# Moving the first head's gate work behind its attention steps and levelling the experts over the heads

### Which function is being tuned?

```python
xn = layernorm(x)
# s: power attention, 8 key heads, 2 query heads on each, D = 128
q, k, v = xn @ Wq, xn @ Wk, xn @ Wv
logG = cumsum(log_sigmoid(6.906768 + xn @ Wg))
a = (q @ k.T / sqrt(128)) ** 2
a = where(causal, a * exp(logG[t] - logG[s]), 0)
y = (a @ v) / (sum(a) + 1e-6)
s = y @ Wc + bc
# ffn: 2 shared experts and 32 routed ones, 6 picked of 32 for a token
gate = top-6-of-4-groups(sigmoid(xn @ Wr.T + br)), normalised, times 2.5
ffn = sum over experts of gate[e] * (square(relu(xn @ W1[e].T)) @ W2[e].T)
      + square(relu(xn @ Ws1.T)) @ Ws2.T
x = x + s * silu(ffn)
```

### What does the change do?

- `FILLED`: head 0 as before; heads 1 to 7 hold four experts each, at places 0, 1, 2 and 4. Heads 1 and 2 lose one each, head 7 gains one, and three experts come behind the heads, `TAIL[2]` between them and the last output product.
- Head 0: on TensorE the turn of the gates moves from ahead of `scores(0, 4)` to behind `scores(0, 5)`, and the two pairs of dummy matmuls around it go; there are two more of them in the place behind `values(1, [1])`. On ScalarE the logarithm and exponential that give the first root move from ahead of `square(0, 2)` to ahead of `square(0, 4)`. On VectorE the gates' weights move behind `a_low(0, 3)`, the roots behind `a_low(0, 4)`, the copy of the gates behind `divide(0, 0)`.
- GpSimd: in every head from 1 on the weights of step 2 are split ahead of the second low sum, where they came behind it, the next mask and the output weights.

```diff
--- before.py
+++ after.py
@@ -37,7 +37,7 @@
 SLOTS = 5
 
 
-FILLED = (" xx x", "xxxxx", "xxxxx", "xxx x", "xxx x", "xxx x", "xxx x", "xxx  ")
+FILLED = (" xx x", "xxx x", "xxx x", "xxx x", "xxx x", "xxx x", "xxx x", "xxx x")
 
 
 def fills(h):
@@ -70,7 +70,7 @@
 MIX_G, MIX_V, MIX_U = range(3)
 CONSTS = 7
 LOG_TERMS = 3
-WARM_UP, WARM_TOKENS, WARM_SCORES, WARM_TURN, WARM_NORM = 13, 3, 3, 2, 14
+WARM_UP, WARM_TOKENS, WARM_SCORES, WARM_NORM = 13, 3, 5, 14
 AHEAD_W = 3
 
 COL_AT = {"bu": 0, "bv": 2, "bg1": 4, "bg2": 5, "conv0": 7, "conv1": 9, "conv2": 11, "conv_b": 13, "bc": 15}
@@ -113,7 +113,7 @@
 
 LAST_OUT = KC * (HKV - 1)
 USERS = ([("qk", turn) for turn in range(REP + 1)] + [user for h in range(HKV) for user in users(h)]
-         + [("z", TAIL[0]), ("out", LAST_OUT), ("z", TAIL[1]), ("out", LAST_OUT + 1)])
+         + [("z", TAIL[0]), ("out", LAST_OUT), ("z", TAIL[1]), ("z", TAIL[2]), ("out", LAST_OUT + 1)])
 USER = {user: n for n, user in enumerate(USERS)}
 
 BETWEEN = range(PIECE["e0", N0 - 1] + AHEAD_W + 1, PIECE["e1", AHEAD_W])
@@ -835,16 +835,15 @@
                 fill(f[1])
                 if h == 0:
                     values(1, [3])
-                    keep_warm_norm(WARM_TURN)
-                    wait_bank("turn", 0)
-                    turn_gates(0, weight0, bank("turn", 0))
-                    keep_warm_norm(WARM_TURN)
                 scores(h, 4)
                 if h:
                     output(h - 1, 0)
                 norm(h, 0)
                 weigh(h, 0)
                 scores(h, 5)
+                if h == 0:
+                    wait_bank("turn", 0)
+                    turn_gates(0, weight0, bank("turn", 0))
                 fill(f[2])
                 if h:
                     output(h - 1, 1)
@@ -861,6 +860,7 @@
             fill(TAIL[0])
             output(HKV - 1, 0)
             fill(TAIL[1])
+            fill(TAIL[2])
             output(HKV - 1, 1)
             out_first(N0 - 1)
             layernorm()
@@ -1034,11 +1034,6 @@
                 if h == 0:
                     v_high(1, [1])
                 square_first(f[0])
-                if h == 0:
-                    act.wait_ge(rt_scaled, 1)
-                    act.activation(masked[:, :, 0:E0], score[:, :, :], ACT.Ln).then_inc(rt_ln, 1)
-                    act.wait_ge(rt_ln, 1)
-                    act.activation(masked[:, :, 0:E0], masked[:, :, 0:E0], ACT.Exp, scale=-0.5).then_inc(rt_root, 1)
                 square(h, 2)
                 square(h, 3)
                 if h == 0:
@@ -1046,6 +1041,10 @@
                 square_first(f[1])
                 if h == 0:
                     v_high(1, [3])
+                    act.wait_ge(rt_scaled, 1)
+                    act.activation(masked[:, :, 0:E0], score[:, :, :], ACT.Ln).then_inc(rt_ln, 1)
+                    act.wait_ge(rt_ln, 1)
+                    act.activation(masked[:, :, 0:E0], masked[:, :, 0:E0], ACT.Exp, scale=-0.5).then_inc(rt_root, 1)
                 square(h, 4)
                 log_norm(h, 0)
                 invert(h, 0)
@@ -1473,26 +1472,26 @@
                     route0_first_weights()
                 a_low(h, 0)
                 a_low(h, 1)
-                if h == 0:
-                    route0_weights()
                 apply_decay(h, 2)
                 apply_decay(h, 3)
                 low_first(f[0])
-                if h == 0:
-                    route0_roots()
                 gate_first(f[1])
                 a_low(h, 2)
                 a_low(h, 3)
                 if h == 0:
-                    copy_gates(0)
+                    route0_weights()
                 apply_decay(h, 4)
                 low_first(f[1])
                 if h:
                     add_output(h - 1, 0)
                 a_low(h, 4)
+                if h == 0:
+                    route0_roots()
                 refine(h, 0)
                 apply_decay(h, 5)
                 divide(h, 0)
+                if h == 0:
+                    copy_gates(0)
                 gate_first(f[2])
                 a_low(h, 5)
                 y_low(h, 0)
@@ -1514,6 +1513,8 @@
             add_output(HKV - 1, 0)
             gate_first(TAIL[1])
             low_first(TAIL[1])
+            gate_first(TAIL[2])
+            low_first(TAIL[2])
             add_output(HKV - 1, 1)
             residual_norm()
             layernorm()
@@ -1673,11 +1674,13 @@
                 split_ahead(step + 1)
                 if h:
                     low_sum0(h)
+                split_ahead(step + 2)
+                if h:
                     low_sum1(h)
                 if h + 1 < HKV:
                     mask(h + 1)
                 split_wc(h)
-                for n in range(2, SLOTS + 1):
+                for n in range(3, SLOTS + 1):
                     split_ahead(step + n)
                     if h == 0 and n == 3:
                         v_low(range(TT))
```

### Where does the old version spend its time?

How to read it: one execution, slowest core, us unless ns; L and a number is a source line. 1 busy time by engine, 2 the same in 40 slices (tenths; PEclk the granted TensorE clock), 3 DMA queues, 4 the chain that set the end, 5 groups by cost and what they waited for, 6 DMA issues and landing times.

```text
span 384.5 us, 5184 instructions; the slowest of 8 cores (382.1 to 384.5 us)
## 1 busy us (share of the span) xinstructions
PE 361.4 (94%) x1709; PEld 295.1 (77%) x1709; DVE 260.9 (68%) x470; ACT 209.3 (54%) x386; POOL 205.0 (53%) x255
## 2 busy tenths in 40 slices
PE   7986999989998999999999999998999989999993
PEld 6765777868777788788788788786797768888882
DVE  5999766755774785785776766775659949553434
ACT  3646565554673665674673674644676435445431
POOL 2556079596456639639549459363014337645631
PEclk9999899999999999999999999999999999999998
DMA  5432306518605703805804705404002374655201
GB/s 159 111 98 69 104 8 176 131 53 216 185 0 158 154 32 83 232 2 88 222 7 131 183 2 138 138 0 125 0 5 79 75 226 154 190 165 172 77 2 55
DMA packets 17499, 40.39 MB, mean 105 GB/s; under 512 B 2528, under 2 KB 3264, under 8 KB 17472
## 3 DMA queue, kind: packets, MB, share of 16 engines
q1 hardware_dynamic: 17472, 40.05, 38.5%
HBM read 39.40 MB, written 0.64 MB: 104 GB/s over the span
## 4 chain that ended last, share of the span: by engine, by line
PE 59%; DVE 17%; ACT 9%; POOL 7%; DMA 3%; issue 3%; SPq 0%; DVEq 0%; POOLq 0%
PE ring_ps L134 12%; PE ring_ps L136 11%; PE ring_ps L135 11%; PE acc_ps L134 5%; PE acc_ps L135 5%; PE acc_ps L136 5%; POOL w_lo L1557 2%; DMA scratch<-gates 2%; PE one_ps L135 2%; PE one_ps L136 2%; PE one_ps L643 2%; PE one_ps L134 2%; DVE qk_lo L1292 2%; POOL v_lo L1634 1%; ACT scratch L928 1%
## 5 line engine op out<-in xcount | busy, mean ns | idle before, releaser
L1557 POOL TENSOR_TENSOR w_lo<-w_raw,w_hi 128x512 fp32r<-128x512 f32 (+1 forms) x57 | 85.4, 1500 | 39.2 <-ACT w_hi L878 35.8
L134 PE MATMUL ring_ps<-xn_hi,w_hi 128*128 128x512 f32 (+1 forms) x208 | 81.5, 392 | 6.0 <-POOL w_lo L1557 3.4
L136 PE MATMUL ring_ps<-xn_hi,w_lo 128*128 128x512 f32 (+1 forms) x208 | 80.5, 387 | 0.0
L135 PE MATMUL ring_ps<-xn_lo,w_hi 128*128 128x512 f32 (+1 forms) x208 | 80.4, 387 | 0.0
L134 PEld LDWEIGHTS ring_ps<-xn_hi,w_hi 128*128 128x128 f32 x208 | 39.1, 188 | 15.1 <-issue 4.1
L938 ACT ACTIVATE a_hi<-ring_ps 128x512 fp32r<-128x512 f32 (+2 forms) x48 | 25.2, 526 | 46.2 <-DVE ring_ps L1302 46.2
L136 PEld LDWEIGHTS ring_ps<-xn_hi,w_lo 128*128 128x128 f32 x208 | 39.1, 188 | 8.1
L135 PEld LDWEIGHTS ring_ps<-xn_lo,w_hi 128*128 128x128 f32 x208 | 39.1, 188 | 6.3
L1644 POOL TENSOR_TENSOR scratch<-scratch 128x512 f32<-128x512 f32 x16 | 21.8, 1362 | 29.9 <-ACT scratch L969 25.6
L1545 POOL CAST w_hi<-w_raw 128x512 fp32r<-128x512 f32 (+1 forms) x43 | 27.8, 648 | 16.1 <-PE ring_ps L136 6.9
L1302 DVE TENSOR_TENSOR ring_ps<-ring_ps,scratch 128x512 f32<-128x512 f32 (+2 forms) x48 | 27.5, 604 | 12.5 <-PE ring_ps L136 12.3
(11 more groups left out here) (258 smaller groups left out, 844.4 us busy)
## 6 DMA issues: line engine op xcount, KB each, us to landing
scratch<-gates SPq DMA_DIRECT2D x24, 512.0 KB, 6.2
w_raw<-in_w_e SPq DMA_DIRECT2D x34, 256.0 KB, 5.1
w_raw<-in_w_e SPq DMA_DIRECT2D x20, 384.0 KB, 3.5
w_raw<-in_w_qk SPq DMA_DIRECT2D x8, 384.0 KB, 3.6
wc_raw<-in_w_c SPq DMA_DIRECT2D x8, 256.0 KB, 3.9
scratch<-g_rows SPq DMA_DIRECT2D x7, 256.0 KB, 6.8
w_raw<-in_w_v SPq DMA_DIRECT2D x4, 256.0 KB, 3.9
w_raw<-in_w_mix SPq DMA_DIRECT2D x3, 256.0 KB, 5.3
```

Source lines behind the costliest of these rows:

```text
L134: pe.matmul(out, w_hi, x_hi, start=first, stop=False)
L135: pe.matmul(out, w_hi, x_lo, start=False, stop=False)
L136: return pe.matmul(out, w_lo, x_hi, start=False, stop=last)
L1557: ins = pool.tensor_tensor(w_lo[:, p % W_SLOTS, there], w_raw[:, p % RAW_SLOTS, there], w_hi[:, p % W_SLOTS, there].bitcast(F32), ALU.subt ...
```

### How fast was the old version?

| | before |
|---|---|
| time, median of 3 (lowest to highest) | 387.2 us (386.81 to 392.51) |
| profiled execution, its own time | 386.26 us |
| its span, slowest core | 384.5 us |
| granted TensorE clock, the 8 cores | 0.991 to 0.999 |
| TensorE busy | 361.4 us (94%) |
| VectorE busy | 260.9 us (68%) |
| ScalarE busy | 209.3 us (54%) |
| GpSimd busy | 205.0 us (53%) |

### What did the forecast say?

TensorE was taken to set the pace of the heads. From 387.2 us, levelling gains 8.3 - 5.9 + 1.3 = 3.7 and head 0 loses 1.7, giving 385.2 us; 380.8 to 388.3 us in 8 of 10 cases.

### What happened to the run time?

Faster: a run takes 0.76% less time than it did.

| | before | after |
|---|---|---|
| time, median | 387.16 us | 384.28 us |
| lowest to highest | 386.81 to 392.51 | 382.84 to 385.37 |
| ratio to before, 95% interval | | 0.9924 [0.9911, 0.9938] |
| profiled execution, its own time | 386.26 us | 382.84 us |
| its span, slowest core | 384.5 us (core 5) | 381.1 us (core 4) |

The kernel is 2.9 us faster, 0.76% by the ratio. To see where the time went, the span is cut at the first score product of each head and at the first product of the second layernorm, which ends the first layer. The boundaries were read from each trace itself. The busy time by stretch, before: heads 1, 2 and 3, and head 7 with the experts behind it.

A forecast was written before the change was run, and what follows sets the result against it.

The forecast's parts named there:

- Heads 1 and 2 with four experts would take 28.0 us each: Heads 1 and 2: with four experts like head 3, either takes 28.0 us, down from 31.61 and 32.65 us.
- They would save 8.3 us: Heads 1 and 2: going from five experts to four removes 3.6 + 4.65 = 8.3 us.
- The two experts would cost 5.9 - 1.3 = 4.6 us where they went: Last head and behind it: two experts add 5.9 us of TensorE work, of which 1.3 us fill idle holes.
- In head 0 TensorE would wait at the gates' turn: Head 0: TensorE reaches the last scores 4 to 5 us sooner, but is expected to wait at the turn instead.
- the first division would come when it did: Head 0, VectorE: same work in another order, roots still ahead of the first division, so its time is unchanged.
- The copy of the gates would move from 40.34 to 47.5 us: Head 0: the copy of the gates comes later, at about 47.5 us instead of 40.34 us.
- The gates would land at 56 us, and VectorE would wait 2 us for them: End of head 0: load issued 2.8 us after the copy, landing 5.3 us later; VectorE waits about 2 us.
- Head 0 would lose 1.7 us: Head 0: VectorE's wait for the gates, ahead of the next head's projections, holds TensorE too and costs 1.7 us.
- the way to a slower kernel: Head 0: TensorE resumes at the lower clock, gates come later still, moved experts fill no hole: 390.3 us; over 2% slower 0.02.

### Why was the prediction right?

The forecast was 385.2 us, 2.0 us faster than before; measured were 384.28 us, 2.9 us faster. The main cause is the levelling: a head with five experts costs 33.2 and 32.7 us of the span, one with four 28.0, and the two experts taken from heads 1 and 2 cost only 4.0 us where they went. Of the 5.2 and 4.7 us that a fifth expert cost, 3.2 and 3.0 were TensorE's own work; most of the rest was a wait of 1.7 us in each head for the low part of a weight piece that GpSimd had not finished. In every kernel measured whose heads 1 and 2 hold four experts this wait is gone on all eight cores, with GpSimd's earlier splits or with its old order. The changed kernel with the gates' work of head 0 put back where it was, that is the levelled experts and the earlier splits alone, took 381.75 us beside 387.84 us, ratio 0.9842 [0.9818, 0.9866], 6.1 us faster. The moved gate work of head 0 takes some 3.2 us of that back (2.1 to 4.3 with the errors of both ratios), to a ratio of 0.9924.

Point by point:

- Heads 1 and 2 with four experts would take 28.0 us each. Right: 27.99 and 28.00 us, TensorE busy 27.8 in each.
- They would save 8.3 us. The term was mis-sized: it is 9.85. The stretch taken for head 1 before was 31.61 us long, but it ended at a mark ahead of head 2's first score; cut where the next head's first score starts, head 1 took 33.18 us. The 1.57 us between the two marks fell out of the sum, and TensorE was busy in 1.5 of them. A stage is to be cut at the same instruction on both sides.
- The two experts would cost 5.9 - 1.3 = 4.6 us where they went. Close: head 7 and what follows it grew from 32.43 to 36.45 us, by 4.02. TensorE's busy time grew by 5.4 us and its idle time there shrank from 1.5 to 0.15 us. So an expert added 2.7 us of busy time there, beside the 3.0 us by which heads 2 and 3 had differed, and the holes filled were 1.4 us, for which 1.3 had been allowed.
- In head 0 TensorE would wait at the gates' turn in place of the wait that it had, and the first division would come when it did. Right: it waits 4.0 us at the turn, and the division's two preparing steps on VectorE begin at 44.86 us instead of 45.26.
- The copy of the gates would move from 40.34 to 47.5 us; measured 47.25. The gates would land at 56 us, and VectorE would wait 2 us for them. Measured: load issued at 50.35 us, gating at 56.98 us, with 2.49 us of waiting on the slowest core and none to 2.1 us on the others. The term was a little short: from the issue of the load to the gating it took 6.6 us on the slowest core, where 5.3 had been reckoned. The changed kernel issues a weight load of 384 KB 0.4 us behind it, which the earlier split on GpSimd allows. With GpSimd's order as before that load came 5.2 us behind, the gating began 4.4 to 5.0 us after the issue on the five cores that waited, and the wait was 0.8 us at most. This was not in the prediction. The time of that kernel was no better for it: ratio 0.992 [0.9902, 0.9939].
- Head 0 would lose 1.7 us. The term was mis-sized: 3.0 us in the trace of the slowest core, 3.2 us by the comparison of the runs. What was missing is that two things hold up the end of head 0. With expert 2 computed without its gate, so that nothing waits for the load, the ratio is 0.9882, 1.6 us better. With 16 dummy matmuls in TensorE's idle time as well, it is 0.9838, as good as the 0.9842 with the gates' work put back. These dummies keep the granted clock between 45 and 50 us at 1.00, where it was 0.50 on the slowest core without them, and head 1 starts 1.0 us sooner. The other 0.7 us between 0.9882 and 0.9838 may not be theirs: without them, four cores of one die also stood at 0.81 from 61 to 69 us, and the two kernels ran on different chips. With the dummies alone the ratio is 0.9951: the clock ahead of the second wait buys nothing as long as the gates are late, and on four cores the clock then fell behind that wait (0.57 to 0.70 between 60 and 64 us).
- The low clock behind the idle time stood in the prediction only as the way to a slower kernel, at up to 390.3 us. It did happen, in all eight cores (0.50 to 0.72 between 45 and 50 us), but behind it stands the wait for the gates, so the two overlap and don't add up to the 5.5 us given there.

So the direction was right, and so were the main steps: four experts leave TensorE only 0.2 us idle in a head, and the gates come late for the first routed expert. Two terms were mis-sized, 2.1 us too little gain from the levelling and 1.3 us too little loss in head 0. They cancelled in large part, and that the total came within 0.9 us is to that extent luck. The prediction took the idle time of the fuller heads from the trace without saying what made it.

How much of the gain belongs to the earlier splits on GpSimd is not settled. The levelling alone, with both other parts as before, had a ratio of 0.9869 [0.9854, 0.9885] on another chip, where its heads 1 and 2 ran at a mean clock of 0.94 on the slowest core, and no wait for a split weight in its trace.

Two of these readings agree with the Trainium skill. The five steps of the roots took 4.8 us while GpSimd was subtracting weights, and 1.4 us when GpSimd was made to wait. "SBUF — State Buffer", section "Who interferes with whom", has it that a VectorE instruction with two SBUF inputs contends with a GpSimd instruction that reads SBUF; four of the five steps have two such inputs, and the trace agrees: one of them took 1.86 us beside GpSimd and 0.29 us without it. TensorE came out of 4.0 us of idle time at the lower clock; "TensorE: Matmul & The Clock Gate", section "What's actually happening", gives 1.2 GHz as the clock of the idle state, and the trace agrees, with 0.50 of 2.4 GHz granted between 45 and 50 us on one core (0.50 to 0.72 over the eight, where the clock rose within the stretch).

### What carries over to other kernels?

Where TensorE is busy 99% of a stage and an identical stage with one more piece of work is longer by more than the piece (here 4.7 to 5.2 us for 2.7 to 3.2 us of TensorE's busy time), spread the pieces evenly, and ask the trace what TensorE waits for in the fuller stage: here it was GpSimd's low part of a weight piece, 1.7 us in each. Before a long chain of small steps, a store, a load and a consumer is moved later for the sake of another engine, count from its last step to its consumer: here the gates need 9.7 us from the start of their copy to the expert that uses them; before, that expert began 13.7 us behind the copy and had room to spare. And when an idle gap is moved, ask what clock TensorE has when it comes out and whether a second wait covers that. Here removing the low clock alone bought nothing, removing the wait alone bought half of the loss, and removing both bought all of it.

### What did the runs show of the hardware?

- Small VectorE steps of 128x128 on SBUF took 0.23 to 0.29 us with GpSimd idle and 0.50 to 1.86 us beside GpSimd's subtractions. Yet making GpSimd wait cost more than it gave (ratio 0.9971 instead of 0.9924): the store of the gates, whose copy ended at 44.07 us, stood until 46.63 us behind a weight load that comes ahead of it in SyncE's program and waited for GpSimd.
- From the issue of the 512 KB load of gates to the start of the instruction that had waited for it, it took 3.5 to 5.4 us by core with no other load within 3 us behind it, and 5.3 to 6.6 us in the changed kernel, with a 384 KB load issued 0.4 us later. In two other kernels with that load as close it took 4.4 to 6.4 us, so the two ranges overlap.
- In the changed kernel TensorE was idle nearly all of 41 to 45 us, and in the 5 us behind that it worked at a mean clock of 0.50 to 0.72, by core. With matmuls of no use in the gap it was 1.00 on all eight.
- Behind the wait of up to 2.6 us ahead of head 1, the clock between 60 and 64 us was 1.00 on all eight cores of the changed kernel. In the kernel with the dummies and the gate in place it was 0.57 to 0.70 on four cores that had waited 2.2 to 2.6 us, and 1.00 on two others that had waited 2.4 and 2.7 us.
- The granted clock also fell with no idle gap in sight: in heads 1 and 2 of one run TensorE was busy 28.70 of 28.76 us at a mean of 0.94. On that run's chip the kernel before took 389.15 us, on the others 386.44 to 387.84. In the run that left expert 2 without its gate, all four cores of one die stood at 0.81 from 61 to 69 us while the other four stood at 1.00.
